# Splitting R's low part into two pieces and spreading the low-band copies over eight steps

## The diff under test

R's low part is written in two pieces, band 0 (224 of the 672 elements of a partition) and then bands 1 and 2, each with a signal of its own. TensorE waits for the first signal ahead of the half-width matmuls of the low part, and for the second ahead of the full-width ones, which come last; ScalarE waits for both ahead of writing `rt` again. The eight copies of the low band in the first unit's mixing, two after each of the first four steps, go one after each of the first eight. That makes GpSimd's loop in this mixing straight code. The copies in the inverse stay as they were.

```diff
@@ mix2 (TensorE)
                 halves(0, 0)
                 halves(0, 1)
-                pe.wait_ge(S["r_lo"], u * NG + g + 1)
+                pe.wait_ge(S["r_lo0"], u * NG + g + 1)
                 halves(1, 0)
                 full(0, 0)
                 full(0, 1)
+                pe.wait_ge(S["r_lo"], u * NG + g + 1)
                 i = full(1, 0)
@@ r_full (ScalarE)
                 if reuse:
+                    act.wait_ge(S["r_lo0"], u * NG + g)
                     act.wait_ge(S["r_lo"], u * NG + g)
@@ mixing (VectorE, last step)
-                tt(bands(1, 1), rt[:, :, :, :], bands(1, 0), ALU.subtract).then_inc(S["r_lo"], 1)
+                for done, b0, b1 in (("r_lo0", 0, 1), ("r_lo", 1, NB)):
+                    tt(bands(1, 1)[:, :, b0:b1, :], rt[:, :, b0:b1, :], bands(1, 0)[:, :, b0:b1, :], ALU.subtract).then_inc(S[done], 1)
@@ r_lo (GpSimd)
-                v.tensor_tensor(bands(slot, 1), rt[:, :, :, :], bands(slot, 0), ALU.subtract).then_inc(S["r_lo"], 1)
+                for done, b0, b1 in (("r_lo0", 0, 1), ("r_lo", 1, NB)):
+                    v.tensor_tensor(bands(slot, 1)[:, :, b0:b1, :], rt[:, :, b0:b1, :], bands(slot, 0)[:, :, b0:b1, :],
+                                    ALU.subtract).then_inc(S[done], 1)
@@ low_copy (GpSimd)
-            def low_copy(u, n):
+            def low_part(u, n, part):
                 pool.wait_ge(S["t_lo"], u * NS1 + (n + 1) * (TLC // 2))
                 pool.nop(nofuse=True)
                 cs = slice(n * TLC, n * TLC + TLC)
-                for part in range(2):
-                    ins = v.tensor_copy(...)
-                ins.then_inc(S["tl_done"], 1)
+                return v.tensor_copy(...)
+            def low_copy(u, n):
+                low_part(u, n, 0)
+                low_part(u, n, 1).then_inc(S["tl_done"], 1)
@@ mixing (GpSimd)
+                def low(n):
+                    i = low_part(u, n // 2, n % 2)
+                    if n % 2:
+                        i.then_inc(S["tl_done"], 1)
                 for o in range(4):
                     step(2 + o, o, 0, o == 0)
                     if p == 0:
-                        low_copy(u, o)
+                        low(o)
                 after()
-                pairs(pool, 2, NG, step, unroll=4, skip=1)
+                if p == 0:
+                    for n in range(4, NG - 2):
+                        step(2 + n, n % 4, n // 4)
+                        if n < 2 * NTL:
+                            low(n)
+                else:
+                    pairs(pool, 2, NG, step, unroll=4, skip=1)
```

More of the change, by code:

```diff
@@ L201, in dynconv_dtcwt_kernel @@
             conv_done x1_lo sq_done acc_done x1_last sums_done sumsq_done m0_diag g_chain pow1 scale_row
-            shift_sums s1_done t_hi t_lo s2_done z_hi z_lo m1_done r_full r_hi r_lo m2_done y2_hi y_hi y_lo
+            shift_sums s1_done t_hi t_lo s2_done z_hi z_lo m1_done r_full r_hi r_lo0 r_lo m2_done y2_hi y_hi y_lo
             rp_full rp_hi rp_lo tl_done i1_done i_hi i_lo f_done o_ready""".split()
@@ L1170, in low_copy @@
                 cs = slice(n * TLC, n * TLC + TLC)
-                for part in range(2):
-                    ins = v.tensor_copy(TL[:, part, cs, :].rearrange("p c (v q) -> p c v q", q=2),
-                                        T[:, part, 0, :, cs, :].rearrange("p v c q -> p c v q"))
-                ins.then_inc(S["tl_done"], 1)
+                return v.tensor_copy(TL[:, part, cs, :].rearrange("p c (v q) -> p c v q", q=2),
+                                     T[:, part, 0, :, cs, :].rearrange("p v c q -> p c v q"))
+            def low_copy(u, n):
+                low_part(u, n, 0)
+                low_part(u, n, 1).then_inc(S["tl_done"], 1)
             def ring_chunk(nn, q):
```

## The computation

```python
x = x + conv_mix(_gn(x), ...)      # layer 0: group norm, 3x3 convolutions mixed by attention
x = x + svt(_gn(x), w1, w2, b1, b2) # layer 1, below; x is 16 images x 64 channels x 112 x 112

yl, yh = _dtcwt_fwd(x)              # a low band yl and six complex high bands yh
z = jnp.transpose(yh, (5, 0, 2, 3, 4, 1)).reshape(2, B, 6, Hh, Wh, nb, bs)
xr, xi = (z[0], z[1])
mult = lambda t, w: jnp.einsum('...bd,bdk->...bk', t, w)
r1 = relu(mult(xr, w1[0]) - mult(xi, w1[1]) + b1[0])
i1 = relu(mult(xr, w1[1]) + mult(xi, w1[0]) + b1[1])
r2 = mult(r1, w2[0]) - mult(i1, w2[1]) + b2[0]
i2 = mult(r1, w2[1]) + mult(i1, w2[0]) + b2[1]
...
return _dtcwt_inv(yl, yh2)          # yh2 is built from r2 and i2
```

## Where the time went without the edit

| what | before |
|---|---|
| median time of 3 runs | 4071.04 us (4069.76 to 4076.81) |
| the profiled execution: time, span | 4074.83 us, 4073.0 us |
| granted TensorE clock, mean | 0.996 of full speed |
| TensorE (PE) busy | 3786.0 us, 93% of the span |
| VectorE (DVE) busy | 2530.2 us, 62% |
| ScalarE (ACT) busy | 2056.0 us, 50% |
| GpSimd (POOL) busy | 1506.0 us, 37% |
| R's low part on GpSimd, 128 x 672 | 416 of 1460 ns each |
| relu into `rt` on ScalarE, two a step | 896 of 539 ns each |
| chain that ended last, by engine | issue 45%, POOL 26%, PE 24% |
| chain that ended last, POOL's R, Y, TL, RP | 11%, 6%, 4%, 3% |

### Profiler output for the unedited kernel

The page is one execution under the profiler, slowest core; times in us unless marked ns, Lnnn a source line. Parts: engine busy times, 40 slices in busy tenths (PEclk is TensorE's granted clock), DMA queues, the critical chain, the costliest instruction groups (busy, mean ns, idle before and its releaser), DMA issues.

```text
span 4073.0 us, 152984 instructions
## 1 busy us (share of the span) xinstructions
PE 3786.0 (93%) x63236; PEld 3284.2 (81%) x63236; DVE 2530.2 (62%) x4308; ACT 2056.0 (50%) x3740; POOL 1506.0 (37%) x1193
## 2 busy tenths in 40 slices
PE   5999999999999999999999999999999999999999
PEld 5788797887878779787887878878788787887877
DVE  4765747657476564766747567475674756747476
ACT  2554636546265463645636456363553635536355
POOL 3433424344243442434325344252432424334243
PEclk9999999999999999999999999999999999999999
DMA  4121221212212122120222202222031220312212
GB/s 121 26 72 45 55 73 32 72 34 55 73 36 73 29 55 77 50 59 25 57 75 54 59 20 66 66 54 64 18 76 53 55 64 23 75 49 55 68 29 71
DMA packets 197314, 225.24 MB, mean 55 GB/s; under 512 B 135184, under 2 KB 166816, under 8 KB 196512
## 3 DMA queue, kind: packets, MB, share of 16 engines
q1 hardware_dynamic: 196640, 215.51, 20.6%
HBM read 108.49 MB, written 51.38 MB: 39 GB/s over the span
## 4 chain that ended last, share of the span: by engine, by line
issue 45%; POOL 26%; PE 24%; DVE 2%; POOLq 1%; ACT 1%; SPq 0%; DMA 0%; DVEq 0%
POOL R L1153 11%; POOL Y L1145 6%; PE PS L458 6%; PE PS L481 4%; POOL TL L1172 4%; PE PS L348 3%; POOL RP L1163 3%; PE PS L444 2%; PE PS L471 2%; PE PS L453 2%; PE PS L467 1%; ACT rt L676 1%; DVE R L785 1%; PE PS L422 1%; PE PS L366 1%
## 5 line engine op out<-in xcount | busy, mean ns | idle before, releaser
L348 PEld LDWEIGHTS PS<-w,xs 128*128 128x128 f16 x13500 | 934.1, 98 | 75.3 <-issue 24.2
L348 PE MATMUL PS<-w,xs 128*128 128x192 f16 (+2 forms) x13500 | 944.6, 231 | 29.3 <-issue 13.0
L1153 POOL TENSOR_TENSOR R<-rt,R 128x672 f16<-128x672 f32 x416 | 607.3, 1460 | 695.1 <-DVE R L949 695.1
L785 DVE TENSOR_TENSOR Y<-PS,Y 128x256 f32 (+3 forms) x896 | 457.2, 552 | 205.5 <-ACT Y L684 204.3
L676 ACT ACTIVATE rt<-PS,b1s 128x448 f32<-128x448 f32 (+1 forms) x896 | 435.9, 539 | 204.5 <-POOL R L1153 171.8
L651 ACT CAST x<-PS 112x512 f32 (+1 forms) x224 | 131.1, 585 | 805.2 <-PE PS L348 805.2
L785 DVE TENSOR_TENSOR x<-PS,x 112x512 f32 (+1 forms) x224 | 154.7, 691 | 604.2 <-ACT Y L657 557.6
L1157 POOL TENSOR_TENSOR xring<-xc,xring 128x896 f16<-128x896 f32 x112 | 204.8, 1828 | 847.9 <-ACT xring L707 847.9
L1145 POOL TENSOR_TENSOR Y<-Y 112x512 f32<-112x512 f32 x208 | 263.8, 1268 | 637.7 <-ACT Y L657 637.7
L401 PE MATMUL PS<-Z,m1w 64*128 64x336 f16 x5376 | 466.3, 305 | 19.6 <-ACT rt L676 17.8
L942 DVE SCALAR_TENSOR_TENSOR Z<-PS,scol,Z 128x672 f16<-128x672 f32 x448 | 407.6, 913 | 102.5 <-ACT Z L668 98.6
(11 more groups left out here) (125 smaller groups left out, 7140.6 us busy)
## 6 DMA issues: line engine op xcount, KB each, us to landing
xc<-in_x SPq DMA_DIRECT2D x448, 224.0 KB, 3.5
xs<-xring SPq DMA_DIRECT2D x476, 114.0 KB, 2.5
out<-O SPq DMA_DIRECT2D x256, 196.0 KB, 2.5
Y<-in_x SPq DMA_DIRECT2D x14, 224.0 KB, 5.5
k_cw<-in_cw SPq DMA_DIRECT2D x1, 1152.0 KB, 5.2
xc<-in_m1raw SPq DMA_DIRECT2D x1, 256.0 KB, 2.6
rt<-in_m2raw SPq DMA_DIRECT2D x1, 128.0 KB, 2.5
k_m1s<-in_m1s SPq DMA_DIRECT2D x1, 128.0 KB, 2.6
```

Source lines behind the costliest of these rows:

```text
L348: i = mm(PS[:, 6 + slot, lo * C:(hi + 1) * C], xsw[:, bass.ds((kk * ROWS + row) * WP + dx, LW)], w16[:, part, w0:w0 + (hi - lo + 1) * C], ...
L785: return v.tensor_tensor(o, a, b_, op)
L1153: v.tensor_tensor(bands(slot, 1), rt[:, :, :, :], bands(slot, 0), ALU.subtract).then_inc(S["r_lo"], 1)
```

## Timing with the edit

Change in run time: -0.3%.

| | before | after |
|---|---|---|
| median time of 9 runs each | 4073.38 us | 4060.97 us (4056.27 to 4065.76) |
| ratio to before | | 0.997, 95% interval 0.996 to 0.998 |
| span of the profiled execution | 4073.0 us | 4058.2 us |

The change makes the kernel 12.4 us faster, 0.3%. The prediction was 31 us faster, to 4040 us. The measured time lies inside the predicted range; the gain is 0.4 of the one that was forecast.

What follows compares the result with a forecast made beforehand. Where the change acts, GpSimd was taken to bound the kernel, for half of one mixing in two. Copies 48, less split 29, plus last low part 12, gave some 31 us faster: 4040 us, range 4005 to 4078.

Steps and rivals of the forecast that it cites:

- GpSimd bounds the first half of the first mixing: In half of one mixing in two, GpSimd makes R's low part and copies the low band, with no idle time.
- spreading the copies gives 48 us: In first mixings the copies cost 4.2 us an image; spread over eight steps, 3.0 come back, 48 us.
- Three steps with RP's low part keep part of the cost: Steps on GpSimd that also hold RP's low part of 1.03 us; 1.2 us an image left for them.
- The split of the last low part, on VectorE, gives 12 us: TensorE's waits for the last low part, 14.4 us, fall away almost entirely because band 0 comes first: 12 us.
- The split on GpSimd costs 0.15 us in about six steps of each mixing: A piece's fixed time lengthens each low part on GpSimd: 0.9 us a mixing, 29 us over 32 mixings.
- later steps wait on Y and hide it: After about six steps of each mixing, waiting on Y hides the split's added time; no separate size given.
- The ring: Low part frees rt, ScalarE refills, VectorE casts, GpSimd starts the next; it paces the second mixing's 3.2 us a step.
- The strongest way to the other side: Ring paces all 13 steps of both mixings, split costs 0.2 us each: 83 us against 60 regained, 4094 us.

## Afterwards

### Why the prediction was right in direction and too large in size

The change puts two things together that have opposite effects. With the eight copies spread over eight steps and nothing else, the kernel took 4027.4 us against 4072.2, 45 us faster. With R's low part split as well, on GpSimd and VectorE, the whole change took 4061.0 us. The main cause of the small gain is the split on GpSimd: with the copies spread and the split kept on VectorE alone the kernel took 4013.3 us, so the split on GpSimd gives some 47 us of 59 back, where the prediction had put 29.

Point by point:

- **GpSimd bounds the first half of the first mixing, and spreading the copies gives 48 us.** Right. The copies, two in a row and up to 2.63 us, left GpSimd no idle time. Spread alone, the first mixing went from 43.64 to 40.96 us from first to last low part, and the kernel gained 45 us. TensorE's wait for R's low part was no measure of it, though: of its 52.4 us 18.0 stay when the copies are spread.
- **Three steps with RP's low part keep part of the cost, 1.2 us an image.** Right, somewhat too small, and the way is now seen. In those steps the copy comes third on GpSimd and runs while VectorE casts R's high part, which then takes 1.15 us in place of 0.51. With the eight copies moved out of those steps the changed kernel took 4030.8 us, 30 us less, or 1.7 us an image by the trace.
- **The split of the last low part, on VectorE, gives 12 us.** Right by itself: with the copies spread, splitting that one alone took off 14.1 us, and TensorE's wait there, 14.4 us before, was gone. In the whole change it is still 14.9 us: TensorE now waits for the cast of R ahead of that low part, and the cast is later since ScalarE's last refill of `rt` waits for GpSimd's longer low part.
- **The split on GpSimd costs 0.15 us in about six steps of each mixing, 29 us, since later steps wait on Y and hide it.** This is the step that failed. The 0.15 was right: two pieces take 1.60 us where one took 1.46. The ring was right too: the low part frees `rt`, ScalarE refills it, VectorE casts it, and GpSimd starts the next. What failed is that later steps hide the rest. The steps of TensorE show it, as the time between the starts of ScalarE's copy of Y, which waits for TensorE's second channel mixing:

```
step to step of the copy of Y, us, means of 16 images, the last step at the end
first mixing,
one piece on GpSimd   3.17 3.79 3.41 3.77 3.55 3.40 3.40 3.40 3.41 3.40 3.40 3.31 1.61
two pieces (after)    3.31 3.95 3.61 3.76 3.85 3.40 3.41 3.66 3.41 3.40 3.69 3.31 2.13
second mixing,
one piece on GpSimd   3.17 3.25 3.30 3.26 3.42 3.40 3.41 3.41 3.41 3.41 3.41 3.32 1.60
two pieces (after)    3.31 3.32 3.61 3.26 3.42 3.69 3.41 3.41 3.42 3.50 3.41 3.32 1.84
```

Both kernels of these rows have the copies spread and the last low part split on VectorE; the first is the one of 4013.3 us. Most late steps of TensorE take 3.40 us in either, with a wait of 0.2 to 0.5 us for Y's low part, as the prediction said. With one piece GpSimd's own steps in the later half of the first mixing are mostly shorter, near 3.24 us, so it gains on TensorE after a delay. With two pieces they are 3.40, as long as TensorE's, so little is made up. This is what reaches TensorE:

- Up to the last step the first mixing grows by 1.36 us and the second by 0.90. Of the twelve steps before the last one, the second mixing pays what the prediction had put (0.9); the first, in which copies still delay three steps, pays half as much again.
- The last step grows by 0.52 and 0.24 us. That the last low part comes late had no place in the prediction.
- Much of it comes by VectorE. TensorE's wait for Z's low part went from 9.4 to 48.7 us over the span. Of its 96 waits, 80 come right behind VectorE's product `lt`, out of which RP is made. `lt` now runs beside GpSimd's low part of R more often: its 128 products take 131.1 us with two pieces and 97.6 with one.

The first two together are 3.0 us an image, 48 in 16 images, against the 47 us that the times give; outside the mixings nothing changed (by 0.06 us an image at most). How much of the growth up to the last step is the longer ring by itself, and how much `lt` beside GpSimd, no run separates.

So the prediction's sum, 48 - 29 + 12, should have been 45 - 47 + 14, which gives the measured 12. (The 47 is the distance between two of the kernels, so this sum comes out by itself; that the 47 is real time in the mixings is what the rows above show.) The strongest way to the other side, the ring pacing all steps of both mixings at 0.2 us each, 83 us, did not come true: in each mixing about half of TensorE's steps kept their length. The measured time fell inside the range because the range was wide, and not because the sum held: the cost of the split in it was 18 us too small.

The trace also shows where the early signal's benefit went. TensorE's wait for R on GpSimd, 52.4 us before the change, is gone after it, but its wait for Z's low part rose from 9.5 to 48.7 us and that for Y's from 78.2 to 94.4. Letting TensorE begin band 0 earlier does not free `rt` earlier, as ScalarE needs both pieces; VectorE's cast comes later and its products run longer, and VectorE makes the low parts of Z and Y behind them.

### What to carry to other kernels

Where a buffer is passed round a ring of engines, splitting one link into pieces adds the fixed time of a piece to every turn, and an early signal pays only for a consumer that ends the wait; here the split of the last step, where no turn follows, took 14 us off, and the split of all others cost 47. Before a cost is called hidden, look at each stage's steps one by one, on the engine that paces the kernel, and ask what lead the ring has left to hide it with: two mixings of the same work differed, 0.90 against 1.36 us ahead of their last steps. When work is spread to where an engine is idle, look also at what the other engine runs in that same moment.

### What the runs showed of the hardware that was not expected

Two subtractions of 224 and 448 elements on GpSimd, back to back, take 1.60 us together, where one of 672 takes 1.46: the time that another piece adds is 0.14 us, and it came back in GpSimd's steps, as means of 16 images, at 0.13 to 0.17 (in the first ten of twelve in the first mixing and the first six in the second).

VectorE's cast from f32 to f16, between two tiles in SBUF, took 1.15 us beside a GpSimd copy and 0.51 without one. The cast began 0.18 us after the copy, at 1139.99 us, and ended at 1141.14, 0.37 us after the copy's end at 1140.77: most of its time passed while the copy ran. The Trainium skill's page "SBUF — State Buffer", in its section on who interferes with whom, says that GpSimd shares a pair of ports with VectorE as an exclusive lock, that casts can enter a mode that needs it, and that the second to issue is blocked until the first is done. By that rule the cast would begin in earnest at 1140.77; the trace agrees roughly, its end coming 0.37 us later where a cast alone takes 0.51.

VectorE's product `lt` of two tiles in SBUF took 1.20 us when it began 0.88 us into a GpSimd subtraction of 1.60, and 0.62 when it began 0.06 us before the end of one.
